# Fetching the first batch's attention results before the last tile is stored, with the buffer ring laid out anew

### Which function is being tuned?

```python
# _L0_xattn_ref: each token has one of four experts, chosen by its id
tid = jnp.clip(token_ids, 0, VOCAB - 1)
expert_ids = jnp.minimum(tid // tokens_per_expert, E - 1)
for e in range(E):
    g = jax.nn.silu(jnp.einsum('bsd,fd->bsf', hidden_states, Wg[e]))
    u = jnp.einsum('bsd,fd->bsf', hidden_states, Wu[e])
    y = jnp.einsum('bsf,df->bsd', g * u, Wd[e])
    out = jnp.where((expert_ids == e)[..., None], y, out)
...
# the step that the change touches, then the feed-forward on its normalized result
x = x + jnp.tanh(g_xattn[0]) * _L0_xattn_ref(_layernorm(x, axis=-1), itok_BxS_13_99985, ctx_2048, ctx_2048, ctx_2048)
x = x + jnp.tanh(g_ffn[0]) * _L0_ffn_ref(_layernorm(x, axis=-1), ...)   # Hadamard transforms, gate, up, down
x = x + jnp.tanh(g_xattn[1]) * _L1_xattn_ref(4, 512, 512, L1_xattn_w, L1_xattn_u, _layernorm(x, axis=-1), ctx_2048)
x = x + jnp.tanh(g_ffn[1]) * _L1_ffn_ref(_layernorm(x, axis=-1), ...)   # 8 routed experts and a shared one
```

### What does the change do?

A count of each expert's tokens among the first 512 (one more small product, and nine VectorE operations in `first_need`) gives the number of tiles that must be stored for the first batch, at least 12. When the last gate-and-up product is done and that many tiles are stored, GpSimd fetches the first batch into `yg_first`, four places that held `xs` and `xh`; the ring is laid out so that these lie in the half that the first weight chunk doesn't use. The rows from tile 12 on are zeroed ahead, on GpSimd's DMA queue. VectorE adds the first batch before it splits the first weights, and 8 of the 16 `w16` groups, not 12, come ahead of the turning.

```diff
-        xs0, xs1, xh0, xh1, xl0, xl1, sg0, sg1, mid0, mid1, hh0, hh1, hl0, hl1, ysb0, ysb1 = run(
+        mid0, mid1, hh0, hh1, hl0, hl1, xl0, xl1, xs0, xs1, xh0, xh1, ysb0, ysb1, sg0, sg1 = run(
...
+        yg_first = [place(f"yg_first{i}", [P, D], RING + (16 + 2 * i) * KB) for i in range(4)]
...
             for t in range(NT0):
                 sp.wait_ge(s_y, t + 1)
+                if t == EARLY:
+                    sp.wait_ge(s_zeroed, 16)
                 sp.dma_start(y_dram[t * P:(t + 1) * P, :], ysb[t % 2][:, :]).then_inc(s_yst[t % 2], 16)
...
                 if t + 4 < NT0:
                     gather(t + 4)
+                if t == 7:
+                    rest = NT0 - EARLY
+                    pool.wait_ge(s_zero, 1)
+                    pool.dma_start(y_dram[EARLY * P:, :].rearrange("(p r) (a d) -> p (r a) d", p=P, d=P),
+                                   zero[:, :].unsqueeze(1).broadcast_to([P, rest * DC, P])).then_inc(s_zeroed, 16)
+
+            pool.wait_ge(s_up, NT0)
+            pool.wait_ge(s_slot, 2)
+            n = pool.value_load(need0_i[0:1, 0:1], min_val=EARLY, max_val=NT0)
+            pool.wait_ge(s_yst[0], (n + 1) // 2 * 16)
+            pool.wait_ge(s_yst[1], n // 2 * 16)
+            pool.wait_ge(s_zero, 1)
+            pool.tensor_tensor(idle[:, 0:1], zero[:, 0:1], zero[:, 0:1], ALU.add)
+            for i in range(4):
+                pool.indirect_dma_start(yg_first[i][:, :], None, y_dram,
+                                        bass.IndirectOffsetOnAxis(ap=slot[:, i:i + 1], axis=0)).then_inc(s_yg[i], 16)
             pool.wait_ge(s_yst[0], 16 * ((NT0 + 1) // 2))
             pool.wait_ge(s_yst[1], 16 * (NT0 // 2))
-            for q in range(NB):
+            pool.wait_ge(s_y, NT0)
+            for q in range(1, NB):
                 for i in range(4 * q, 4 * q + 4):
                     if q >= 1 and i == 4 * q + 3:
                         inv_std(q - 1, q - 1)
...
-            for n in range(12):
+            for n in range(8):
                 w16(n)
...
-            for n in range(12, 16):
+            for n in range(8, 16):
                 w16(n)
...
+            def first_need():
+                far = base[:, E0 * TT + E0:E0 * TT + 2 * E0]
+                chain(dve.tensor_scalar(reach0_i[:, :], far, float(P - 1), None, ALU.add))
+                chain(dve.tensor_scalar(reach0_i[:, :], reach0_i[:, :], 7, None, ALU.logical_shift_right))
...
+                chain(dve.tensor_reduce(need0[:, :], reach0[:, :], AX.X, ALU.max))
+                chain(dve.tensor_scalar(need0[:, :], need0[:, :], float(EARLY), None, ALU.max))
+                dve.tensor_copy(need0_i[:, :], need0[:, :]).then_inc(s_slot, 1)
...
+                if t == 4:
+                    first_need()
...
-                    dve.scalar_tensor_tensor(out=xres[:, i, :], in0=yg[i % 4][:, :], scalar=gates[:, 0:1], in1=xres[:, i, :],
+                    from_y = yg_first[i] if q == 0 else yg[i % 4]
+                    dve.scalar_tensor_tensor(out=xres[:, i, :], in0=from_y[:, :], scalar=gates[:, 0:1], in1=xres[:, i, :],
...
+            residual(0)
             gu_low(0, 0)
-            gu_low(0, 1)
-            residual(0)
+
+            dve.wait_ge(s_down, NT0)
             dve.wait_ge(s_rstd, NT0 + 1)
             for i in range(4):
                 norm(xnf[:, i, :], xres[:, i, :], i, rstd[:, i:i + 1]).then_inc(s_xnb, 1)
+            gu_low(0, 1)
             half_mix(0, 0)
```

More of the change, by code:

```diff
@@ L22 @@
 NT0 = TT + E0 - 1
+EARLY = 12
 F0 = 2048
@@ L121, in program @@
         wlim = keep("wlim", [P, DC])
+        reach0 = keep("reach0", [P, E0])
+        reach0_i = keep("reach0_i", [P, E0], I32)
+        has0 = keep("has0", [P, E0])
+        need0 = keep("need0", [P, 1])
+        need0_i = keep("need0_i", [P, 1], I32)
+        idle = keep("idle", [P, 2])
         wub = keep("wub", [P, DC])
@@ L144, in program @@
         W_AT = 3840
-        xs0, xs1, xh0, xh1, xl0, xl1, sg0, sg1, mid0, mid1, hh0, hh1, hl0, hl1, ysb0, ysb1 = run(
[L148 to L151, removed]
+        mid0, mid1, hh0, hh1, hl0, hl1, xl0, xl1, xs0, xs1, xh0, xh1, ysb0, ysb1, sg0, sg1 = run(
+            RING, ("mid0", [P, D]), ("mid1", [P, D]), ("hh0", [P, DC, P], F32R), ("hh1", [P, DC, P], F32R),
+            ("hl0", [P, DC, P], F32R), ("hl1", [P, DC, P], F32R), ("xl0", [P, DC, P], F32R), ("xl1", [P, DC, P], F32R),
+            ("xs0", [P, D]), ("xs1", [P, D]), ("xh0", [P, DC, P], F32R), ("xh1", [P, DC, P], F32R),
+            ("ysb0", [P, D]), ("ysb1", [P, D]), ("sg0", [P, D]), ("sg1", [P, D]))
+        yg_first = [place(f"yg_first{i}", [P, D], RING + (16 + 2 * i) * KB) for i in range(4)]
         xs, xh, xl, sg, mid = (xs0, xs1), (xh0, xh1), (xl0, xl1), (sg0, sg1), (mid0, mid1)
         hh, hl, ysb = (hh0, hh1), (hl0, hl1), (ysb0, ysb1)
-        tab_in = place("tab_in", [T_ROWS, P], RING + 30 * KB)
+        tab_in = place("tab_in", [T_ROWS, P], RING + 26 * KB)
         nat = place("nat", [P, 2, DC, D], DOWN)
@@ L168, in program @@
         upto, base, cmp, ntile, tend, tstart, tcmp, tex, tex_i, slot_f, lane_i, tile_i, lane_f, tile_f, from_f, from_i, st0, mv0, va0, rs0 = run(
-            WN + 8 * KB, ("upto", [P, E0, TT]), ("base", [P, E0 * TT + E0]), ("cmp", [P, E0, TT]), ("ntile", [P, E0]),
+            WN + 8 * KB, ("upto", [P, E0, TT]), ("base", [P, E0 * TT + 2 * E0]), ("cmp", [P, E0, TT]), ("ntile", [P, E0]),
             ("tend", [P, E0]), ("tstart", [P, E0]), ("tcmp", [P, 48, E0 - 1]), ("tex", [P, 48]), ("tex_i", [P, 48], I32),
@@ L511, in _ @@
                 sp.wait_ge(s_dst[i], 16 * TT // 2)
-            sp.wait_ge(s_zeroed, 16 * 5)
+            sp.wait_ge(s_zeroed, 16 * 6)
             for t in range(TT + 2, TT + NT1 - 2):
@@ L731, in _ @@
             pool.wait_ge(s_zero, 2)
-            pool.wait_ge(s_zeroed, 16 * 5)
+            pool.wait_ge(s_zeroed, 16 * 6)
             inv_std(10, NB - 1)
@@ L1090, in _ @@
             pe.matmul(bank[5][:, 0:n], ones, ge[:, 0:E0, :].rearrange("p e i -> p (e i)"), start=False, stop=True)
-            pe.matmul(bank[5][:, n:n + E0], ones, upto[:, :, TT - 1], start=True, stop=True).then_inc(s_rank, 1)
+            pe.matmul(bank[5][:, n:n + E0], ones, upto[:, :, TT - 1], start=True, stop=True)
+            pe.matmul(bank[5][:, n + E0:n + 2 * E0], ones, upto[:, :, 3], start=True, stop=True).then_inc(s_rank, 1)
             for j in range(TT):
@@ L1504, in _ @@
             n = E0 * TT
-            chain(dve.tensor_copy(base[:, :], bank[5][:, 0:n + E0]))
+            chain(dve.tensor_copy(base[:, :], bank[5][:, 0:n + 2 * E0]))
             rank = base[:, 0:n].rearrange("p (e i) -> p e i", i=TT)
@@ L1569, in x_stats @@
                 dve.tensor_scalar(va0[:, t % 4:t % 4 + 1], mv0[:, t % 4, 1:2], EPS, None, ALU.add).then_inc(s_var, 1)
+            def first_need():
+                far = base[:, E0 * TT + E0:E0 * TT + 2 * E0]
+                chain(dve.tensor_scalar(reach0_i[:, :], far, float(P - 1), None, ALU.add))
+                chain(dve.tensor_scalar(reach0_i[:, :], reach0_i[:, :], 7, None, ALU.logical_shift_right))
+                chain(dve.tensor_scalar(has0[:, :], far, 0.0, None, ALU.is_gt))
+                chain(dve.tensor_copy(reach0[:, :], reach0_i[:, :]))
+                chain(dve.scalar_tensor_tensor(out=reach0[:, :], in0=tstart[:, :], scalar=1.0 / P, in1=reach0[:, :],
+                                               op0=ALU.mult, op1=ALU.add))
+                chain(dve.tensor_tensor(reach0[:, :], reach0[:, :], has0[:, :], ALU.mult))
+                chain(dve.tensor_reduce(need0[:, :], reach0[:, :], AX.X, ALU.max))
+                chain(dve.tensor_scalar(need0[:, :], need0[:, :], float(EARLY), None, ALU.max))
+                dve.tensor_copy(need0_i[:, :], need0[:, :]).then_inc(s_slot, 1)
             def x_norm(t):
```

### What did one profiled run look like?

The page is one execution under the profiler, slowest core; times in us unless marked ns, Lnnn a source line. Parts: engine busy times, 40 slices in busy tenths (PEclk is TensorE's granted clock), DMA queues, the critical chain, the costliest instruction groups (busy, mean ns, idle before and its releaser), DMA issues.

```text
span 1269.3 us, 17800 instructions
## 1 busy us (share of the span) xinstructions
PE 1210.6 (95%) x5789; PEld 1014.5 (80%) x5790; DVE 659.9 (52%) x1214; ACT 448.3 (35%) x754; POOL 458.2 (36%) x395
## 2 busy tenths in 40 slices
PE   3999989999999999999999988898999999999998
PEld 3788767787788878888788877787778888888887
DVE  7555358655446564656455657757623224333331
ACT  3333343333233523343245327564122222222222
POOL 2221023000022211321233414233766627986665
PEclk9999999999999999999999999998899999999999
DMA  7722158654759965794786503124553525645553
GB/s 246 290 83 67 54 204 329 251 198 187 276 184 323 337 226 197 261 360 177 242 310 240 182 1 116 34 87 164 226 183 121 203 83 172 218 147 176 174 160 128
DMA packets 64489, 241.75 MB, mean 190 GB/s; under 512 B 8428, under 2 KB 10696, under 8 KB 50728
## 3 DMA queue, kind: packets, MB, share of 16 engines
q1 hardware_dynamic: 41144, 155.93, 33.3%
q0 software_dynamic: 22816, 84.72, 20.4%
q10 hardware_dynamic: 464, 0.27, 0.1%
HBM read 165.13 MB, written 75.76 MB: 190 GB/s over the span
## 4 chain that ended last, share of the span: by engine, by line
PE 81%; DVE 8%; issue 3%; ACT 3%; DMA 2%; POOL 1%; SPq 0%; ACTq 0%; DVEq 0%; POOLq 0%
PE bank L1187 25%; PE bank L1354 18%; PE bank L1213 12%; PE bank L1387 9%; PE bank L1121 5%; PE bank L1143 4%; PE bank L1321 2%; PE bank L1372 1%; PE bank L1168 1%; PE bank L1158 1%; POOL xs_sorted L774 1%; DMA xs_sorted<-row,slw 1%; PE bank L1104 1%; PE bank L1131 1%; PE bank L1365 1%
## 5 line engine op out<-in xcount | busy, mean ns | idle before, releaser
L1187 PE MATMUL bank<-xTh,G 128*128 128x512 f32 x1024 | 275.0, 396 | 0.0
L1187 PEld LDWEIGHTS bank<-xTh,G 128*128 128x128 f32 x1024 | 190.8, 188 | 43.1 <-issue 5.3
L1354 PE MATMUL bank<-W,dxh 128*128 (+2 forms) x880 | 207.1, 378 | 11.1 <-DVE dmid L1813 8.2
L1354 PEld LDWEIGHTS bank<-W,dxh 128*128 128x128 f32 x880 | 164.5, 192 | 26.4 <-issue 11.2
L1213 PE MATMUL bank<-DN,bhh 128*128 128x512 f32 x512 | 157.9, 390 | 0.0
L1187 PE MATMUL bank<-xTl,G 128*128 128x512 f32 x512 | 137.1, 390 | 0.0
L1387 PE MATMUL bank<-W,dhh 128*128 (+1 forms) x440 | 127.3, 411 | 2.2 <-ACT dys L1026 2.1
L1671 DVE SCALAR_TENSOR_TENSOR bs<-bank,tab,bs 128x512 f32<-128x512 f32 x64 | 46.8, 731 | 147.1 <-PE bank L1187 147.1
L1811 DVE TENSOR_TENSOR dmid<-bank,dsg 128x384 f32<-128x384 f32 x55 | 30.5, 555 | 169.8 <-ACT dsg L1016 169.8
L1213 PEld LDWEIGHTS bank<-DN,bhh 128*128 128x128 f32 x512 | 96.2, 188 | 22.0 <-issue 2.4
L1187 PEld LDWEIGHTS bank<-xTl,G 128*128 128x128 f32 x512 | 96.1, 188 | 20.5
(11 more groups left out here) (273 smaller groups left out, 1947.8 us busy)
## 6 DMA issues: line engine op xcount, KB each, us to landing
G<-gate_up_split SPq DMA_DIRECT2D x48, 1024.0 KB, 7.5
DN<-down_split SPq DMA_DIRECT2D x24, 1024.0 KB, 4.9
gate_up_split<-G SPq DMA_DIRECT2D x16, 1024.0 KB, 6.9
wst<-in_L_ffn_w POOLq DMA_DIRECT2D x16, 896.0 KB, 5.5
y_all<-dys SPq DMA_DIRECT2D x55, 256.0 KB, 2.0
xs_sorted<-zero POOLq DMA_DIRECT2D x3, 3328.0 KB, 20.3
xsd<-xs_sorted SPq DMA_DIRECT2D x39, 256.0 KB, 3.2
down_split<-DN SPq DMA_DIRECT2D x8, 1024.0 KB, 4.1
```

The costliest lines, as they stand in the source:

```text
L1187: mm = pe.matmul(bank[m][:, :], G[:, c % 2, f, h, m, i, :], a[b % 2][:, i, :], start=(n == 0), stop=(n == 3 * DC - 1))
L1354: mm = pe.matmul(bank[o][:, 0:width], a[par][:, k, :], w[:, bass.ds(slot, 1), at + k * step:at + k * step + width].rearrange("p a n -> p ( ...
```

### How fast was the old version?

| what | value |
|---|---|
| median of three runs | 1278.4 us |
| the profiled execution | 1271.4 us, span 1269.3 us |
| TensorE busy, products | 1210.6 us (95%) |
| VectorE busy | 659.9 us (52%) |
| ScalarE busy | 448.3 us (35%) |
| GpSimd busy | 458.2 us (36%) |
| mean granted TensorE clock | 0.986 |
| share of the chain that ended last | TensorE 81%, VectorE 8%, issue 3%, ScalarE 3%, DMA 2% |

### What happened to the run time?

Run time stayed within half a per cent, down by 0.31%.

The changed kernel takes 1273.16 us (median of 20 runs, 1269.66 to 1275.15), the kernel before 1277.03 us on the same chips (20 runs, 1271.06 to 1286.33). The ratio is 0.9969 with a 95% interval of 0.9956 to 0.9982: 0.31% faster, 3.9 us by the medians. The profiled execution of the changed kernel took 1273.5 us; that of the kernel before, 1271.4 us, was near the fastest end of its times, so the two spans can't be subtracted.

A forecast was written before the change was run, and what follows sets the result against it. The prediction took TensorE to bound the kernel in the tile stage and after the handover. From 1278.4 us it took 4.6 for the wait and added 0.4 for the additions: 1274.2 us, range 1271.0 to 1278.2.

The forecast's parts named there:

- The wait, and the chain that ends it: Handover from attention tiles to feed-forward: TensorE's 4.57 us wait almost goes; first transpose at about 164.3 us, product groups end at 164.4.
- The size of the gain at the handover: Between attention tiles and feed-forward stage: the gain is the 4.57 us for which TensorE stood waiting for the normalized first batch.
- The split of the down weights: At the handover: TensorE stops after 8 product groups instead of 12, at 164.4 us; the four moved groups cover VectorE's mixing.
- That the gain reaches the end: After the handover: TensorE is the limit, so the 4.57 us gain should reach the end of the kernel.
- What was added: Nine small VectorE operations in tile 4's slack and zeroing 1.8 MB on the input gathers' queue: 0.4 us allowed for all.
- the zeroing of 1.8 MB: Tile stage: about 11 us on the gathers' queue; rival: it delays gathers and stores, TensorE stands about 6 us, about 1280 us.

### Why the prediction held in its sum and missed in two of its terms

The main cause of the 3.9 us is the early fetch of the first batch. TensorE no longer stands for it between the attention tiles and the feed-forward stage, and the first gate product starts at 179.2 us instead of 186.0. With only that fetch put back behind the last store, and the rest of the change kept (12 groups of down weights ahead in both), the first gate product went from 179.0 to 183.4 us and the time from 1272.7 to 1279.5 us; by the ratios to the kernel before, 0.9976 (interval 0.9957 to 0.9996) and 1.002 (1.0002 to 1.0037), that is 0.44% or 5.6 us, of which the handover shows 4.4. How large the whole change's gain is stands less firm: a second set of ten executions of the changed kernel gave a ratio of 0.999 (0.9966 to 1.0013; medians 1273.8 and 1277.2 us), after 0.9969 in the first set.

**The wait, and the chain that ends it.** I had said that TensorE's 4.57 us wait for the normalized batch goes, and that the one link left behind the last store, the reciprocal deviation that GpSimd runs after three fetches of the second batch, brings the first transpose to about 164.3 us, just when TensorE runs out of its eight groups. It held: GpSimd took that step at 161.77 us, VectorE had the first rows normalized at about 163.4, and the transposes started at 164.14 us without a wait. One detail was off and cost nothing: the statistics were over at 159.1 us, 1 us behind the last store's landing and not ahead of it, while GpSimd was still busy with its three fetches until 161.7.

**The size of the gain at the handover** was too small. I counted 4.57 us; from the first product of the down weights to the first gate product it went from 30.8 to 24.3 us, 6.5 us. The term that I left out is the clock: before, TensorE came out of its wait at half the clock (granted 0.50 from 173 to 174 us, and 1.00 again from 176 on), and the sixteen transposes took 3.33 us; without the wait the clock stayed at 1.00 and they took 1.91 us, 1.4 us less. The last half us lies in the product groups and in the mixing (VectorE's sums and differences of the turned batch and TensorE's products behind them), at the full clock in both kernels; 0.16 us of it is a wait for VectorE's part that is gone. The wait and the transposes go together over the runs: after 8.01, 4.57, 3.63 and 3.52 us of standing they took 3.53, 3.33, 3.65 and 3.38 us, after 2.10 and 1.14 us they took 1.94 us. The Trainium skill, "TensorE: Matmul & The Clock Gate", section "What's actually happening", tells of a clock gate with two rates, 1.2 and 2.4 GHz, that falls back to the lower one when the engine has been idle. By that rule a wait can cost more than its own length, and the traces agree for the four longer waits, behind which the granted clock was 0.50; behind the 2.10 and 1.14 us it stayed at 1.00.

**The split of the down weights** (8 of 16 groups ahead of the transposes and not 12) was to bring TensorE to the transposes just as the batch is ready, and the four groups moved behind the transposes were to cover the mixing. It isn't needed: with the early fetch and 12 groups ahead, as before, TensorE waited 0.16 us for the mixing, the first gate product came at 179.0 us and the time was 1272.7 us. With 8 groups ahead and the late fetch TensorE stood for 8.01 us, and the time was 1285.0 us.

**That the gain reaches the end**, as TensorE is the limit afterwards, held. A shift at the handover does: eight idle products put into the changed kernel moved its first gate product by 6.8 us and the end by 8 to 8.6 us. From the first gate product to the first eviction of the last stage all eleven traces (the two kernels twice each, and seven variants of them) lie between 594.0 and 595.1 us.

**What was added** I priced at 0.4 us, and that failed. Where I had looked, in the tile stage, it costs nothing: the last store was issued at 155.8 instead of 156.0 us, and TensorE was busy for 50.00 of 50 us as before. But the changed kernel with the late fetch was 0.2% slower than the kernel before (interval 0.02 to 0.37%), and without the zeros too 0.33% slower (0.12 to 0.53%), 2.6 to 4.2 us, though its handover was no longer (29.1 and 30.6 us, before 30.3 to 30.8). The changed kernel with eight idle products ahead of its first gate product, which then came at the same 186.0 us as in the kernel before, was 0.6% slower (0.35 to 0.88%). So a gain of 5.6 to 6.5 us, less a cost of some 3 us, leaves about the 3.9 us, and that my 1274.2 us came close to the measured 1273.2 is luck: the two terms that I got wrong have opposite signs.

**What that cost is stays open.** It is not the zeroing of 1.8 MB (without it the time was 1279.6 us), and hardly the 192 bytes by which later buffers moved: the changed kernel without that shift was no faster (1273.5 us, ratio 0.999, 0.9966 to 1.0014), and the kernel before with that shift alone stood at 1.0011, with an interval (0.9984 to 1.0037) that holds both 1 and the cost. The traces show it neither in the tile stage nor at the handover nor in the feed-forward steps, which leaves the last stage (the routed experts), and there one kernel varies by more than the cost: from the first gate product to the end two executions of the kernel before took 1083.3 and 1095.6 us, and the changed kernels 1091.3 to 1098.1. The three traces with the old code and its 12 groups average 1088.5 us, the eight others 1093.6 (one of them the old code with 8 groups); three traces with such a spread don't prove a difference. Within the last stage the traces differ in three places: up to the tenth tile (101.1 to 104.5 us), from there to the 14th (43.6 to 53.8) and in the 36th (8.3 to 14.1); from the 14th to the 35th and from the 36th to the last tile all eleven agree to 0.5 us. In the 36th TensorE waited for a load of sorted rows in six of seven traces of changed code and in two of four of the old code; that the cost lies there is a guess which so few traces don't show. The new ring, the new order on VectorE and the nine small operations were not tried apart.

**The losses in the last stage** that the first two traces seemed to put down to the change, 13.1 and 4.6 us in two tiles, come without the change too: a second execution of the kernel before lost 13.5 and 5.8 us in the same tiles, and the changed kernel with the eight idle products lost nothing in the second.

### What carries over to other kernels?

When TensorE waits at a stage boundary for a chain of stores, fetches and statistics, ask which part of the chain needs the last tile at all; what can start while the last tiles are still being multiplied takes the wait away, and the half-rate products behind the wait with it. Reckon a wait of TensorE of several us (here 3.5 and more) as its length plus the half-rate stretch behind it, and look for that stretch in the granted clock. Before the trace of a changed kernel is compared stage by stage, take a second trace of the old one: where one stage varies by 12 us, a single pair can put any story on the change.

### What did the runs show of the hardware?

- TensorE, with its operands ready, can take 8.3 us for eight products, their starts 0.7 to 2.1 us apart, where eight just before took 1.88 us. It stood there at "issue", waiting for nothing the profile shows. The granted clock in the changed kernel was still 1.00 from 893 to 897 us, then 0.71 from 897 to 901 and 0.50 from 901 to 905, so the slow issue came first and the low clock after it. Such waits, 3.4 to 7.7 us in all, came around the tenth tile of the last stage in nine of eleven traces, in kernels with and without the change; what holds TensorE there is open.
- In the 36th tile of the last stage TensorE waited 1.5 to 2.3 us for a load of sorted rows in eight of eleven traces, and the tile took 11.3 to 14.1 us; in the other three there was no such wait, and it took 8.3 us.
- Two executions of the kernel before agree to 0.2 us from the 18th to the 31st tile of the last stage (109.3 and 109.5 us) and differ by 12 us from the first gate product to the end.
